# Moving the low-rank products and the layernorm tiles to other attention steps, and x to GpSimd's queue

### What does this kernel compute?

```python
xn = layernorm(x)                                   # x: 8 x 8192 x 1024, float32, no affine part
# chunked attention, 16 heads of 64, chunks of 128 rows
q, k, v = proj(xn, wq, bq), proj(xn, wk, bk), proj(xn, wv, bv)
intra = softmax(q k^T / 8) v                        # inside the chunk
inter = softmax(q kmean^T / 8, causal over chunks) vmean   # means of each chunk
attn = (intra + inter) wo^T + bo
# low-rank feed-forward part, rank 256, width 4096
P = xn U1;  H = gelu(P V1 + b1);  Q = H U2;  ffn = Q V2 + b2
out = x + attn + ffn
```

### What does the change do?

The low-rank products of block i + 1 move from steps 0 and 1 to steps 2 and 3. The x tiles are loaded by GpSimd's queue, one DMA for four blocks of 32 rows; two at the start of a block, two in steps 4 and 5 (5 and 6 in block 0). Applying and turning two of them moves from steps 1 and 2 to 4 and 5; the second pair is measured in steps 6 and 7 (the last one after the residual add of step 7) instead of 4 and 5; ScalarE's Ln and Exp move from the ends of steps 0 and 6 to those of 3 and 7. In block 0 two tiles are measured in steps 2 and 3 instead of 0 and 1, and the sum of the two bias rows is made ahead of `vm_add(0)`.

```diff
@@ bank_table, attention(i), and the same in TensorE's and VectorE's loops
-            if s < 2 and more:
-                fill(("p", i + 1, s))
+            if s in (2, 3) and more:
+                fill(("p", i + 1, s - 2))
@@ SyncE
-            def load_x(t):
-                if t < 4 * nsc:
-                    i, j = t // 4, t % 4
-                    sp.wait_ge(v_xn, t - 1)
-                    for p in range(4):
-                        row = 512 * i + 128 * p + 32 * j
-                        sp.dma_start(out=x_tile(t)[32 * p:32 * p + 32, :],
-                                     in_=x_h[row:row + 32, :]).then_inc(d_x[t % 2], 16)
...
-                    load_x(4 * i + 8)
-                    load_x(4 * i + 9)
...
-                    if s in ((1, 2) if i else (2, 3)):
-                        load_x(4 * i + 10 + s - (1 if i else 2))
-                    if i == 0 and s < 2:
-                        load_x(8 + s)
+                    if i == 0 and s < 3:
                         load_res(s)
@@ GpSimd
+            def load_x(t):
+                if t < 4 * nsc:
+                    i, j = t // 4, t % 4
+                    gp.wait_ge(v_xn, t - 1)
+                    gp.dma_start(out=x_tile(t), in_=x_h[512 * i:512 * i + 512, :].rearrange(
+                        "(p j b) e -> j p b e", p=4, j=4)[j]).then_inc(d_xg[t % 2], 16)
...
             for i in range(nsc):
+                load_x(4 * i + 8)
+                load_x(4 * i + 9)
                 for s in range(8):
                     normalise(8 * i + s)
                     if i and s < 3:
                         add_bias(4 * i + s)
+                    if s in ((4, 5) if i else (5, 6)):
+                        load_x(4 * i + 10 + s - (4 if i else 5))
@@ VectorE
             for s in HALVES:
                 v_out(0, s)
+            ve.wait_ge(d_bob, 32)
+            after_own(ve.tensor_tensor(bob2[:], bob2[:], b2_tmp, ALU.add))
             vm_add(0)
...
                         t = 4 * i + 8
-                        s0 = 1 if i else 2
-                        if i == 0 and s < 2:
-                            ln_stats(t + s)
+                        s0 = 4 if i else 5
+                        if i == 0 and s in (2, 3):
+                            ln_stats(t + s - 2)
                         elif s0 <= s < s0 + 2:
                             ln_apply(t + s - s0)
                             xn_blocks(t + s - s0)
-                        elif s0 + 3 <= s < s0 + 5:
-                            ln_stats(t + 2 + s - s0 - 3)
+                        if i and s == 6:
+                            ln_stats(t + 2)
                     inverses(n)
...
                     if s >= 4:
                         o_out(i, (s - 4) // 2, s % 2)
+                    if s == 7 and i + 2 < nsc:
+                        if i == 0:
+                            ln_stats(t + 2)
+                        ln_stats(t + 3)
@@ ScalarE
-                    if i + 2 < nsc and s in ((0, 6) if i else (2, 7)):
-                        inverse_std_pair(4 * i + 8 + 2 * (s >= 6))
+                    if i + 2 < nsc and s == (3 if i else 4):
+                        inverse_std_pair(4 * i + 8)
                     if not more and s >= 2:
                         av_out(n - 2)
+                    if i + 2 < nsc and s == 7:
+                        inverse_std_pair(4 * i + 10)
```

More of the change, by code:

```diff
@@ L208, in build_nc @@
     d_x = [sem(f"d_x{j}") for j in range(4)]
+    d_xg = [sem(f"d_xg{j}") for j in range(2)]
     d_xp = [sem(f"d_xp{j}") for j in range(4)]
@@ L390, in _ @@
                         load_res(4 * i + 2)
-                    if s in ((1, 2) if i else (2, 3)):
-                        load_x(4 * i + 10 + s - (1 if i else 2))
-                    if i == 0 and s < 2:
-                        load_x(8 + s)
+                    if i == 0 and s < 3:
                         load_res(s)
-                    elif i == 0 and s == 2:
-                        load_res(2)
                     if s == 5:
@@ L707, in attention @@
                         value(i + 1, s)
-                    if s < 2 and more:
-                        low_rank(i + 1, s)
+                    if s in (2, 3) and more:
+                        low_rank(i + 1, s - 2)
                     if n == 2:
@@ L764, in ln_stats @@
                 if t >= 8:
-                    ve.wait_ge(d_x[t % 2], 16 + 64 * ((t - 8) // 2 + 1))
+                    ve.wait_ge(d_xg[t % 2], 16 * ((t - 8) // 2 + 1))
                 elif t >= 4:
@@ L999, in _ @@
                             xn_blocks(t + s - s0)
-                        elif s0 + 3 <= s < s0 + 5:
-                            ln_stats(t + 2 + s - s0 - 3)
+                        if i and s == 6:
+                            ln_stats(t + 2)
                     inverses(n)
-                    if s < 2:
-                        p_out(i + 1, s)
+                    if s in (2, 3):
+                        p_out(i + 1, s - 2)
                     if n == last - 1:
@@ L1008, in _ @@
                     if n == 2:
-                        ve.wait_ge(d_bob, 32)
-                        after_own(ve.tensor_tensor(bob2[:], bob2[:], b2_tmp, ALU.add))
                         bias_row_out(0)
```

### What did one profiled run look like?

How to read it: one execution, slowest core, us unless ns; L and a number is a source line. 1 busy time by engine, 2 the same in 40 slices (tenths; PEclk the granted TensorE clock), 3 DMA queues, 4 the chain that set the end, 5 groups by cost and what they waited for, 6 DMA issues and landing times.

```text
span 1732.8 us, 34778 instructions; the slowest of 8 cores (1712.2 to 1732.8 us)
## 1 busy us (share of the span) xinstructions
PE 1644.3 (95%) x9984; PEld 772.5 (45%) x9984; DVE 1048.0 (60%) x1791; ACT 1096.0 (63%) x3267; POOL 479.4 (28%) x346
## 2 busy tenths in 40 slices
PE   6978999999999999999999999999999999999976
PEld 3433444444444444444444444444444444444432
DVE  3446565654746657474765756667575775756575
ACT  5425576665757667576766666666576766657763
POOL 2003142230413213041331414224051431414242
PEclk9999999999999999999999999999999999999988
DMA  9964644546454455545544463454545444552524
GB/s 181 196 131 129 177 118 155 135 132 161 126 177 123 136 140 160 164 120 162 132 139 131 150 191 102 141 137 144 161 119 178 125 131 131 149 169 77 155 82 151
DMA packets 136069, 247.74 MB, mean 143 GB/s; under 512 B 17872, under 2 KB 83408, under 8 KB 133072
## 3 DMA queue, kind: packets, MB, share of 16 engines
q1 hardware_dynamic: 132720, 229.80, 45.4%
q0 software_dynamic: 3168, 15.73, 5.2%
HBM read 160.53 MB, written 98.57 MB: 150 GB/s over the span
## 4 chain that ended last, share of the span: by engine, by line
PE 68%; DMA 10%; DVE 5%; issue 5%; another core or an unknown queue 4%; ACT 4%; SPq 3%; DVEq 0%; POOL 0%; ACTq 0%; POOLq 0%
PE B L503 15%; PE B L603 12%; PE B L633 12%; PE B L645 11%; PE B L515 7%; DMA scr<-TT 6%; PE B L607 3%; PE B L586 2%; ACT Ex L1058 2%; DMA AT<-scr 2%; SPq L354 2%; DMA x_ring<-L_attn_hidden_states 2%; DVE negm L867 2%; PE B L548 2%
## 5 line engine op out<-in xcount | busy, mean ns | idle before, releaser
L436 POOL TENSOR_TENSOR Ex<-Ex,rz 128x1024 bf16<-128x1024 bf16 x124 | 235.0, 1895 | 1188.7 <-DVE rz L893 1188.7
L1031 ACT ACTIVATE H_rot<-B,small 128x512 bf16<-128x512 f32 x480 | 326.3, 687 | 203.5 <-PE B L633 202.9
L1058 ACT ACTIVATE Ex<-B,negm 128x128 bf16<-128x128 f32 x992 | 353.0, 381 | 120.3 <-DVE negm L867 118.8
L633 PE MATMUL B<-P_fm,V 128*128 128x512 bf16 x1024 | 296.9, 380 | 1.2 <-DVE P_fm L830 1.2
L645 PE MATMUL B<-H_rot,U 128*128 128x512 bf16 x960 | 278.2, 379 | 0.0
L914 DVE TENSOR_TENSOR out_st<-B,out_st 128x512 f32<-128x512 f32 x128 | 88.4, 691 | 290.1 <-PE B L607 290.1
L603 PE MATMUL B<-wo,attn 128*128 128x512 bf16 x1024 | 246.6, 384 | 6.3 <-DVE Q_fm L835 2.8
L515 PE MATMUL B<-wv,xn_fm 128*128 128x512 bf16 x960 | 228.6, 381 | 9.4 <-DVE P_fm L830 9.4
L503 PE MATMUL B<-xn_fm,wq 128*128 128x512 bf16 x960 | 221.2, 381 | 8.3 <-DVE bob L920 5.9
L503 PE MATMUL B<-xn_fm,wk 128*128 128x512 bf16 x960 | 223.4, 387 | 0.0
L1058 ACT ACTIVATION_READ_ACCUMULATOR Ex<-B,negm 128x1 f32 x992 | 218.2, 220 | 0.0
(11 more groups left out here) (110 smaller groups left out, 1758.0 us busy)
## 6 DMA issues: line engine op xcount, KB each, us to landing
scr<-TT SPq DMA_DIRECT2D x128, 384.0 KB, 3.0
AT<-scr SPq DMA_DIRECT2D x496, 96.0 KB, 2.3
out_st<-L_attn_hidden_states SPq DMA_DIRECT2D x64, 512.0 KB, 5.6
out<-out_st SPq DMA_DIRECT2D x64, 512.0 KB, 3.1
x_ring<-L_attn_hidden_states SPq DMA_DIRECT2D x224, 128.0 KB, 5.7
scr_x<-xn_bl SPq DMA_DIRECT2D x14, 1024.0 KB, 6.6
xn_fm<-scr_x SPq DMA_DIRECT2D x56, 256.0 KB, 5.5
U<-L_ffn_U POOLq DMA_DIRECT2D x5, 512.0 KB, 18.0
```

The costliest lines, as they stand in the source:

```text
L436: gp.tensor_tensor(e, e, rz1[:, 8 * (n % 2):8 * (n % 2) + 8].unsqueeze(2) .to_broadcast([128, 8, 128]), ALU.mult).then_inc(p_norm, 1)
L633: mm = pe.matmul(out[:], V1[:, (g * 2 + rc) * 128:(g * 2 + rc + 1) * 128], P_fm[:, rc * 512:(rc + 1) * 512], start=(rc == 0), stop=(rc == 1))
L1031: ac.activation(h_of(i, g), B[b][:], AF.Gelu_apprx_tanh, bias=b1_f[:, g:g + 1]).then_inc(read[b], 1)
L1058: ex = ac.activation(ex_of(n)[:, (4 * r + p) * 128:(4 * r + p + 1) * 128], B[S_EVEN + r][:, p * 128:(p + 1) * 128], AF.Exp, bias=negm[:, o ...
```

### What were the times without the change?

| what | value |
|---|---|
| time before, median of 3 runs (lowest to highest) | 1738.78 us (1736.52 to 1740.49) |
| the profiled execution's own time | 1734.65 us |
| its span on the slowest core; on all cores | 1732.8 us; 1712.2 to 1732.8 us |
| busy: TensorE (PE), ScalarE (ACT), VectorE (DVE), GpSimd (POOL) | 95%, 63%, 60%, 28% |
| TensorE's granted clock, mean of the slowest core | 0.985 |
| scr<-TT, DMA, 384 KB x128, issue to landing | 3.0 us |
| AT<-scr, DMA, 96 KB x496, issue to landing | 2.3 us |
| x_ring<-x, DMA, 128 KB x224, issue to landing | 5.7 us |
| SyncE's queue waiting for scr<-TT to land | 124.4 us in 51 waits |

### What happened to the run time?

New time over old: 1.0528, so slower.

The changed kernel takes 1830.05 us (median of 4 runs, 1822.92 to 1836.92) against 1738.03 us before (median of 4 runs, three of which gave the 1738.78 us stated ahead): ratio 1.0528, 95% interval 1.0481 to 1.0575. It is 92 us slower, where 8 us less were forecast, and lies far above the range of 1714 to 1745.

The account below looks back on a forecast made before the run. The prediction took TensorE, busy for 95% of the span, to set the time, so only its idle time counted. Gains of 30, 9 and 2 us less losses of 21 and 11 made 9 us gained: 1730 us, range 1714 to 1745.

Parts of the forecast that it names:

- The wait for AT falls from 32.6 to 3 us: Steps 2 and 3, av waiting for AT: all but 3 us of 32.6 us was to go, 30 us gained.
- 9 us in block 0 from x tiles asked for earlier: Block 0: TensorE's 9.4 us wait for a PSUM bank, behind VectorE standing at x tiles, was to go, 9 us gained.
- 2 us from the earlier bias sum: Block 0: the bias sum made earlier was to gain 2 us.
- 21 us lost at the score banks in step 0: Step 0, 15 blocks: scores reached earlier wait for banks ScalarE leaves at 741.3; 1.4 of 1.73 us idle, 21 us lost.
- 11 us lost at the first gelu: End of step 7, 14 blocks: later gelu table load makes the fourth V1 product stand about 0.8 us, 11 us lost.
- The sum, 1730 us: Whole kernel: 30 + 9 + 2 - 21 - 11 = 9 us gained, so 1730 us; faster by over 0.2% given 0.65.
- The strongest way to slower: Both new waits in full, x loads meeting TT stores, half the AT wait staying: 1745 us; slower by over 0.2% given 0.21.

### Why was the prediction wrong?

**The main cause.** The new DMA reads four blocks of 32 rows through a source pattern whose outermost dimension is 4, and so it runs on 4 of the 16 DMA engines: their busy share is 0.26 to 0.27 while it runs, and on SyncE's queue only four engines counted its end. Each carries 32 rows, 128 KB, and the tile takes 11.3 us to land. The loads of AT (the attention weights on their way to TensorE), issued in the same steps, are spread over all 16 engines and are through only when their rows have got past those of x on the busy four; they took up to 10.1 us instead of 4.2, and TensorE stood. With the same single DMA reading 128 consecutive rows (other rows than the attention needs, but the same work) the kernel took 1727.71 us instead of 1830.05, the tile landed in 5.3 us and TensorE's wait for AT was 7.5 us instead of 77.6. With the same four blocks read by four DMAs of 32 rows it took 1728.15 us, so neither the size of one DMA nor the addresses cost the time.

The size of it can be read from these two kernels, on their slowest cores: the spans are 1835.1 and 1725.1 us, 110.0 apart. TensorE's wait for AT makes 70.1 of that (77.6 - 7.5; on the other seven cores it is 63.7 to 72.8 us against 6.1 to 9.3). The other 39.9 us are TensorE's busy time, 1674.9 against 1635.0: after its idle stretches the granted clock falls. This line of the changed kernel's timeline stands behind two waits for AT, of 3.00 and 2.34 us; its 16 matmuls took 5.30 us, where the same product one step earlier took 3.62:

```profile
831.53 5.30 PE L499 MATMUL B<-xn_fm,wk 128*128 128x512 bf16 x16
```

The windows of the changed kernel show the granted clock at 0.72 from 831.0 to 837.0, a mix of its two levels of 1.2 and 2.4 GHz, and at 1.00 from 820.0 to 831.0. In the list of groups the k products, which stand in these steps, took 407 ns each in the changed kernel, 387 before, and 379 with the consecutive rows.

The Trainium skill's page "DMA: Bandwidth & Descriptors", section "Why a DMA increments its semaphore by 16 and not by 1", states the rule: a DMA is split over the largest number of engines, at most 16, that divides the outermost dimension (of a size above 1) of both source and destination. By that rule 4 and 128 give 4 engines, 128 and 128 give 16, and 2 and 64 give 2. The traces agree for the four blocks (DMA share 0.26, 1830 us) and the consecutive rows (share 0.92 to 1.04, 1728 us); with two DMAs of two blocks (1876 us) the record of every DMA packet shows at most two rows of x under way for 250 of the 550 us in which any is.

**The steps of the prediction, one by one.**

- *The wait for AT falls from 32.6 to 3 us, as SyncE's queue is cleared, the x loads go to steps 4 and 5, and a low-rank product stands ahead of `av`.* This is the step that failed. The wait rose to 77.6 us. The prediction took the moved x load as the same load at another time, and gave the new form of the DMA, four blocks in one, no cost: it runs on 4 of 16 engines, and AT stands behind it. The reasoning about steps was sound: with the new steps and the old four DMAs the wait was 5.7 us on SyncE's queue, 5.5 on GpSimd's.
- *9 us in block 0 from x tiles asked for earlier, 2 us from the earlier bias sum.* TensorE's wait of 9.4 us for a bank behind VectorE's copy of the low-rank product (P_fm) no longer shows in the changed kernel, nor that of 5.9 us behind the bias rows; the second was put at 2.
- *21 us lost at the score banks in step 0.* It came: 27.1 us, where 1.8 had been, so 25. The bank time was read a little early: ScalarE's last read of them ends at 740.99 + 0.40 = 741.39, not 741.3, which alone gives 22.
- *11 us lost at the first gelu.* It came: 15.8 us.
- *The sum, 1730 us.* With everything of the change but the form of the DMA, the kernel took 1727.5 (SyncE's queue) or 1728.2 us (GpSimd's). The total is near the forecast, but not by the sum: on the slowest cores, the kernel with consecutive rows has 90.1 us idle instead of 88.5 before, so the new waits cancel all that the old ones gave, and its gain is in busy time, 1635.0 against 1644.3 us, at a mean granted clock of 0.991 instead of 0.985. Long waits were exchanged for short ones, and the granted clock was higher; that the one brought the other was not tried by itself. The prediction had no term for the clock, neither in this gain nor in the loss above.
- *The strongest way to slower: x on GpSimd's queue meets the TT stores, 1745 us.* It named the right victim, the wait for AT, and the wrong reason, the queue. With four DMAs a tile on GpSimd's queue nothing was lost; the new load with the old steps took 1838.29 us.

### What carries over to other kernels?

Before DMAs are merged by a rearranged source, read the outermost dimension of both access patterns: here 4 meant 4 engines, and the transfers in flight beside it, which use all 16, paid. In the profile this looks like a wait for DMA at a low DMA share (here 0.26), and a packet count that changed while the bytes did not. An idle stretch of TensorE can cost more than its length: here 40 us of TensorE's busy time at a lower granted clock came on top of 70 us of waits.

### What did the runs show of the hardware that was not expected?

A DMA from GpSimd's queue that moves its rows on few engines comes with many more packets than rows. The changed kernel has (32,736 - 3,168) / 56 = 528 packets a tile on the software queue: 128 rows, 16 for the semaphore, and 384 more (fillers), 12 x 32, of about 4 bytes each (0.08 MB more in 18,816 packets more than the 13,920 of the four DMAs on this queue). (3,168 are the packets that this queue has without x.) With two DMAs of two blocks it is (62,304 - 3,168) / 112 = 528 again, now for each DMA of 64 rows: 64, 16, and 448, which is 14 x 32. With consecutive rows it is 144, 128 and 16, and nothing more. So each unused engine seems to get as many fillers as a used one gets rows; the counts fit, but what the packets are, and on which engines they run, was not tried. They are not what costs: in the trace's record of every DMA packet, the small ones of a tile take 3.3 us of engine time in all, its rows 28.5, and the one DMA on SyncE's queue has none of them and took longest.

The same four blocks cost more on SyncE's queue (1897.04 us) than on GpSimd's (1830.05). There the stores of TT (the weights that VectorE has transposed, on their way to DRAM) are held up, and through them VectorE (118.0 us of waits for them, against 14.8) and TensorE. The packet records show the order within that queue: of a TT store issued at 615.26 behind an x tile of 613.62, 96 of 128 rows are under way by 617.1, and the last 32 only from 621.8 to 623.9, as the rows of x, which ran from 615.4 to 623.1, came to their end. On GpSimd's queue x and AT take turns instead. In the same run the page of the profile gives 5.4 us from issue to landing for x, which is misleading: each of these DMAs counts its semaphore five times, once early and four times late, and from the first count to the last it takes 10.2 us (median). The Trainium skill's page "DMA: Bandwidth & Descriptors", section "Why a DMA increments its semaphore by 16 and not by 1", says that a DMA from SyncE takes the lowest-numbered engines each time, and one from GpSimd that uses fewer than 16 goes round. No run here tells which engines were used, so how much of the 67 us between the two is that, and how much the order within one queue, stays open.
